# Edge-feature scatters: 112 beside L0's router and shared expert instead of 162, five per tile in L0's expert stage instead of four

### What does this kernel compute?

```python
x = x + _L0_gnn_ref(_layernorm(x), edge_index, L0_gnn_W, L0_gnn_b)
x = x + _L0_ffn_ref(_layernorm(x)[None], ...)[0]      # shared expert + top 2 of 8 experts
x = x + _L1_gnn_ref(_layernorm(x), edge_index, edge_attr_256, ...)[0:3125]
...                                                    # L1 to L3 follow

def _L0_ffn_ref(x, Wr, W1s, b1s, W2s, b2s, W1p, b1p, W2p, b2p):   # D=256, F=1024, E=8
    shared = gelu(x @ W1s + b1s) @ W2s + b2s
    rw = softmax(x @ Wr); topw, topi = top_k(rw, 2); ...
    h = gelu(einsum('bsd,edf->bsef', x, W1p) + b1p)
    priv = einsum('bsef,efd->bsed', h, W2p) + b2p
    return shared + einsum('bsed,bse->bsd', priv, mask)

def _L1_gnn_ref(x, edge_index, edge_attr, ...):
    msg = relu(x[src] + edge_attr)                     # edge_attr: 50000 x 256
    agg = zeros_like(x).at[dst].add(msg)
    ...
```

### What was edited?

It moves feature scatters, and the loads that feed them, between two stages. With 12 odd and 13 even tiles, the router and shared-expert stage issues 12 x 5 + 13 x 4 = 112 of them instead of 12 x 7 + 13 x 6 = 162. The expert stage issues five per tile instead of four, from its third tile on. Their order, their total and everything else stay.

```diff
     def fused_sync(self, s):
...
-            self.side.edges.sync(s, 7 if t % 2 else 6)
+            self.side.edges.sync(s, 5 if t % 2 else 4)
 
     def fused_gpsimd(self, g):
         for t in range(T):
             if t:
                 g.wait_ge(*self.hid[1].n(t + 1))
-            self.side.edges.gpsimd(g, 3)
+            self.side.edges.gpsimd(g, 2)
             if t:
                 g.wait_ge(*self.out2.n(t))
-            self.side.edges.gpsimd(g, 4 if t % 2 else 3)
+            self.side.edges.gpsimd(g, 3 if t % 2 else 2)
...
     def expert_gpsimd(self, g):
...
             if self.shared and k >= 2:
-                self.side.edges.gpsimd(g, 2)
+                self.side.edges.gpsimd(g, 3)
                 if k >= 6:
                     g.wait_ge(*self.e_y.n(k - 5))
                 self.side.edges.gpsimd(g, 2)
...
         m0 = Moe(K, 0, 8, 2, 1024, 56, "L0_", "L0_wr", "L0_br", 4096, shared=True, post=post_add,
-                 side=SideWork(edges, (0, 4, 0), source, (0, 0, 0)))
+                 side=SideWork(edges, (0, 5, 0), source, (0, 0, 0)))
```

### What did one profiled run look like?

The page is one execution under the profiler, slowest core; times in us unless marked ns, Lnnn a source line. Parts: engine busy times, 40 slices in busy tenths (PEclk is TensorE's granted clock), DMA queues, the critical chain, the costliest instruction groups (busy, mean ns, idle before and its releaser), DMA issues. The chain is left out here.

```text
span 5518.2 us, 86899 instructions
## 1 busy us (share of the span) xinstructions
PE 4402.2 (80%) x20098; PEld 2865.2 (52%) x20098; DVE 3535.3 (64%) x12222; ACT 2212.4 (40%) x7655; POOL 3303.1 (60%) x3591
## 2 busy tenths in 40 slices
PE   7888769799867778488699848988597688878868
PEld 4433338699723335344455526666495333346536
DVE  8778883210267774626566678887414688878875
ACT  7903543233333334123333345554143455545421
POOL 3777776766467773633677737775124377768720
PEclk8958999899856668556899979999697799999978
DMA  2233357899667772142444448886474488877500
GB/s 67 65 106 104 106 123 224 272 327 327 198 184 205 207 206 39 55 117 79 127 127 128 126 115 284 277 282 195 146 212 129 121 233 231 229 216 229 171 19 24
DMA packets 525546, 914.70 MB, mean 166 GB/s; under 512 B 93073, under 2 KB 375648, under 8 KB 516608
## 3 DMA queue, kind: packets, MB, share of 16 engines
q0 software_dynamic: 155264, 449.78, 29.2%
q1 hardware_dynamic: 309354, 330.73, 19.0%
q10 hardware_dynamic: 60438, 128.64, 7.5%
HBM read 739.18 MB, written 169.61 MB: 165 GB/s over the span
## 5 line engine op out<-in xcount | busy, mean ns | idle before, releaser
L1064 POOL DMA_INDIRECT small<-tabA,idxD x830 | 803.8, 968 | 273.2 <-issue 145.0
L1118 PE MATMUL bank<-small 128*125 128x256 f32 x1660 | 726.5, 548 | 275.8 <-DVE small L1081 171.3
L1118 PEld LDWEIGHTS bank<-small 128*125 128x125 f32 x1660 | 331.1, 247 | 667.2 <-DVE small L1081 353.3
L3015 POOL DMA_INDIRECT small<-tabC,idxD x415 | 408.7, 985 | 190.3 <-SPq L202 64.1
L2753 POOL DMA_INDIRECT big<-tabB,idxD x415 | 395.1, 952 | 197.5 <-issue 89.9
L1650 DVE COPY small<-bank 128x256 f32<-128x256 f32 x176 | 74.8, 425 | 663.5 <-PE bank L1705 663.5
L2540 POOL DMA_INDIRECT big<-tabT,idxS x415 | 412.4, 994 | 139.7 <-issue 107.8
L3093 PE MATMUL bank<-big,cst 128*125 128x512 f32 x830 | 426.5, 595 | 0.5 <-ACT big L3080 0.5
L1093 DVE TENSOR_TENSOR big<-big,bank 125x256 f32 x830 | 346.2, 417 | 118.8 <-PE bank L1118 91.7
L1694 PE MATMUL bank<-small,big 128*128 128x128 f32 (+1 forms) x3040 | 394.6, 286 | 0.0
L1619 POOL DMA_INDIRECT small<-tabA,small x176 | 168.1, 955 | 377.4 <-PE bank L1681 226.2
(11 more groups left out here) (514 smaller groups left out, 11085.9 us busy)
## 6 DMA issues: line engine op xcount, KB each, us to landing
big<-in_L_w ACTq DMA_DIRECT2D x56, 1024.0 KB
small<-eaS SPq DMA_DIRECT2D x415, 128.0 KB
eaS<-small SPq DMA_DIRECT2D x415, 128.0 KB, 3.4
big<-eaS SPq DMA_DIRECT2D x415, 128.0 KB, 3.5
big<-in_L2f_w ACTq DMA_DIRECT2D x64, 512.0 KB
eaB<-in_ea SPq DMA_DIRECT2D x215, 128.0 KB
big<-rowsD SPq DMA_DIRECT2D x104, 256.0 KB, 4.2
ytab<-small ACTq DMA_DIRECT2D x176, 128.0 KB
```

The lines of the kernel that those rows point to most:

```text
L1064: g.indirect_dma_start(out=self.gb[k % self.RG], out_offset=None, in_=K.tabA, in_offset=row_index(K.idxD, k)).then_inc(*self.got.up(k))
L1118: p.matmul(self.K.bank[k % 4][0:PT, 0:D], self.oh[k % self.RO][:, 0:PT], self.gb[k % self.RG], start=True, stop=True).then_inc(*self.summe ...
L3015: g.indirect_dma_start(out=self.gb[k % self.RG], out_offset=None, in_=K.tabC, in_offset=row_index(K.idxD, k)).then_inc(*self.got.up(k))
```

### How fast was the old version?

| what | value |
|---|---|
| median of 3 runs | 5534.44 us (5524.71 to 5535.81) |
| profiled execution: its own time / its span | 5520.04 us / 5518.2 us |
| granted TensorE clock, mean | 0.856 |
| busy: TensorE, VectorE, GpSimd, ScalarE | 4402.2, 3535.3, 3303.1, 2212.4 us |
| DMA moved | 914.70 MB, mean 166 GB/s |
| feature scatters from the nine buffers (L974) | 215 + 4 x 44 = 391, from 796 to 1438 us |

### What was predicted before the run?

It took the expert stage to be bound by GpSimd's six transfers per tile or the DMA engines' time, beyond TensorE's 7.14 us tile. Sum: 5534 - 21 (earlier start) + 28 (expert stage) = 5541 us, within 5518 to 5562.

### Faster or slower?

Change in run time: +0.72%.

The changed kernel takes 5563.29 us (5557.49 to 5576.69, 10 runs). Beside it the kernel before takes 5524.27 us (5518.41 to 5538.05, 10 runs). The ratio is 1.0072, with a 95% interval of 1.0059 to 1.0085: slower by 39 us.

A forecast was written before the change was run, and what follows sets the result against it.

The forecast's parts named there:

- The start of the expert stage: Meeting of all engines before the expert stage: falls near 1041 us, stage starts near 1043.3 instead of 1064.44, 21 us gained.
- GpSimd's count of transfers: Expert stage: six indirect transfers of 1.26 us make 7.6 us, 0.4 over TensorE's tile; over 51.4 tiles 23 us.
- These overlap and aren't added: Expert stage: costs of 23 us by GpSimd's count and 32 us by the DMA's overlap; 28 us taken in all.
- The DMA engines as a limit: Expert stage: one more load and scatter take 0.76 us per tile against a free 0.14, leaving 0.6, or 32 us.
- What fetching ahead absorbs: Expert stage: weights and gathered rows fetched ahead absorb some 5 us of the added cost, once.
- The base: Whole kernel before the change: 5534 us, the time from which the forecast's gain and cost were counted.

### Why was the prediction wrong?

**The start of the expert stage: right.** The claim was that GpSimd, with 50 scatters fewer, is done before VectorE at the meeting of the engines, and that the expert stage starts 21 us earlier. It started 23.5 us earlier (1040.9 instead of 1064.4 us).

**GpSimd's count of transfers: right in kind, near in size.** The claim was that six indirect transfers of 1.26 us make 7.6 us per tile against TensorE's 7.14, which costs the stage 23 us. TensorE's tile was 7.25 us (50 tiles in 362.4 us); 7.14 came from counting 42 tiles into 300 us. With one GpSimd addition of 1.28 us per tile in the place of the fifth load and scatter, the stage grew from 418.5 to 438.9 us, by 20.4. In the changed kernel with its chunk loads left out it lasted 440.4 us.

**"These overlap and aren't added": the step that failed.** The prediction had 23 us by GpSimd's count and 32 us by the DMA engines' time, and took the larger, less 5 us for what is fetched ahead. It counted GpSimd's tile by issues alone; its waits for loads had no term. The two costs did not overlap. GpSimd works through one list in order: it waits for a chunk's load, scatters it, and only then comes to the next tile's gather. So its issues (7.6 us) and its waits for loads (0.8 us) stand one behind the other, and its tile took 8.46 us. Of the 63.8 us by which the stage grew, about 20 are the sixth transfer and 42 to 43 are waits for loads: 41.9 us went when the chunk loads were left out, and 43.4 us lie between the kernel with the addition and the changed one. The sign of it stood in the trace of before: GpSimd already spent 31.2 us of that stage in waits for loads, without the 0.30 us before each transfer. They cost nothing, because five transfers (6.3 us) and those waits (0.6 us) stayed below TensorE's tile of 7.25 us. With a sixth transfer the sum is 8.2 us, above it. Had the two terms been added, from the base of ten runs, the forecast would have been 5524 - 21 + 50 = 5553 us, still 10 us short, as the waits cost 42 and not 32.

**The DMA engines as a limit: wrong in kind.** The prediction worked out that their time for one more load and scatter, 0.76 us per tile, would exceed the 0.14 us that were free. Yet after the change they were less full (0.93 instead of 0.98 of the same 300 us) and moved less (308 instead of 326 GB/s). Their load acts by making GpSimd wait for chunks: with half of each tile's weights left out, the share over the stage was 0.81 instead of 0.87, the waits were all but gone, and the stage lasted 435.5 us instead of 482.3 with every chunk load and scatter in place. The Trainium skill, "DMA: Bandwidth & Descriptors", section "Issuing engines are not separate DMA queues", states that transfers started by different engines run on the same 16 DMA engines and interleave. The run with half of the weights agrees: with less loaded from ScalarE's queue, GpSimd hardly waited for the chunks loaded from SyncE's.

**What fetching ahead absorbs: little of its 5 us shows.** The 54th tile's gather was issued 10.8 us before its transpose in the kernel before and 7.7 us after the change, so some 3 us of the lead were used up. From that transpose to the end of the stage took 2.7 us longer (41.5 instead of 38.8), at a lower granted clock (0.94 instead of 0.99), and the whole stage still grew by 63.8 us. TensorE's clock is part of how the lost time appears: after waits for gathered rows its matmuls ran partly at the lower clock, and its busy time rose by 21.8 us beside 42.0 us more of idleness. It did not set the pace of the gathers, as GpSimd waited for TensorE's progress for only 3.0 us in 4 waits (12.8 us in 16 before).

**The base** was 5534.44 us from three runs; ten runs gave 5524.27. So the range was laid some 10 us too high and still ended just below the measured 5563.29.

The main cause of the outcome: the fifth load and scatter per tile turn GpSimd's in-order list into the pace of the expert stage, 8.46 us per tile instead of TensorE's 7.25, which costs 63.8 us and outweighs the 23.5 us won at the meeting before it. The kernel took 5563.29 us instead of 5524.27.

### What carries over to other kernels?

Where one in-order engine feeds the critical one and does side work too, its time per tile is its issues plus its waits for anything but the critical engine's own progress, also those that cost nothing so far. Add both and compare that sum with the tile before work is moved to it. The waits can grow with the change, too: here from 31.2 to 40.5 us. A busy share of two thirds (199 of 300 us on GpSimd before the change) said little: of its 101 idle us, 52.5 were the 0.30 us or so before each transfer, 36.2 waits for loads and 11.4 waits for TensorE.

### What did the runs show of the hardware?

- GpSimd needed 1.26 us per indirect transfer (0.96 busy, 0.30 ahead of it) in the router and shared-expert stage (DMA share 0.75) and in the expert stage (0.98) alike. The Trainium skill, "Perfetto Trace Analysis", section "Summary: the profiler window per engine type", says that the profiled window of a transfer issued from GpSimd ends with the generation of its descriptors and hides the movement of data. The trace agrees that the movement lies outside: TensorE's wait for the rows of a gather with a bar of 0.98 us ended 7.4 us after the gather's start.
- From 1100 to 1400 us the tile's gather landed in the median 5.5 us after its issue before the change (DMA share 0.98), 4.2 us in the changed kernel with half of the weights (0.87) and 3.3 us in it with the chunk loads left out (0.82). The time to landing fell with the other traffic.
- Beside one GpSimd addition of 128 x 512 elements per tile, VectorE's copies of 128 x 8 elements took 481 ns in the mean instead of 182 without it, while its copies of 128 x 256 elements from TensorE's banks took 425 ns in both.
